# Two attention and expert stages of a four-stage kernel, ordered by sequences instead of by passes over all sequences

### What is the reference?

```python
x = x + ln(delta_rule(ln(x)))                    # first stage
x = x + ln(six_local_attention_layers(ln(x)))    # second stage
x = x + ln(causal_attention(ln(x)))              # third stage
x = x + ln(experts(ln(x)))                       # fourth stage

def causal_attention(x):        # one head, q, k and v by 128x128 weights, scale 1/sqrt(128)
    a = softmax(where(causal, q @ k.T * gamma, -inf))
    return a @ v

def experts(x):                 # 16 experts, top 3, all of them computed for every row
    raw = softmax(x @ gate)
    g = raw * mask_of_top_3(raw)
    g = g / max(sum(abs(g)), 1e-12)
    out = relu(x @ W1[e] + b1[e]) @ W2[e] + b2[e]      # 128 -> 256 -> 128
    return sum_e(g[e] * out[e])
```

### Which lines change?

The third and fourth stage work by sequences. The shift is undone by TensorE straight from XA (a product of the XA slice with half of the identity), so xu goes; one column of XA behind each sequence is set to zero for that. Each normalization (kind 1: the second stage's result, 2: the third stage's input, 3: its result, 4: the fourth stage's input) is done for one sequence, named (kind, sequence), in a begin on VectorE, seeds of the inverse root by Ln and Exp on ScalarE, an end on VectorE, and a write on ScalarE (which was on VectorE); the sums are on GpSimd, but for the last. In the third stage only (1, 0), (1, 1) and (2, 0) stand ahead of the attention of sequence 0; nine others are begun and ended ahead of an attention's first maxima, and their rows are written on ScalarE in pairs between its exponentials. The loops of the third stage are unrolled, and the copy xb goes. In the fourth stage the router, the choice of experts and the biases run for one sequence at a time, and the first two experts take the groups of a sequence before the next sequence's choice. The last pair of experts is normalized and stored by sequences.

```diff
--- before.py
+++ after.py
@@ -270,6 +270,7 @@
...
             pool.memset(XA[:, :, 0:1], 0.0)
+            pool.memset(XA[0:HALF, :, T:T + 1], 0.0)
             step(pool.memset(Zq[:, :, :, :], 0.0))
             Zf = Zq[:, :, :, :].rearrange("p h k c -> p h (k c)")
...
@@ -1573,6 +1574,67 @@
                 layer(l, l < DEPTH - 1)
...
+    def begin(self, dve, step, src, lo, n, waits=()):
+        for q in range(lo, lo + n):
+            for at, s, c in waits:
+                if at == q - lo:
+                    dve.wait_ge(s, c)
+            ins = dve.bn_stats(self.st[:, q, :], src(q))
+        step(ins)
+        for q in range(lo, lo + n):
+            ins = dve.bn_aggr(self.mv[:, q, :], self.st[:, q, :])
+        step(ins)
+        r = slice(lo, lo + n)
+        dve.tensor_scalar(self.var[:, r], self.mv[:, r, 1], LN_EPS, None, ALU.add).then_inc(self.var_ready, 1)
...
+    def seeds(self, act, step, k, lo, n):
+        r = slice(lo, lo + n)
+        act.wait_ge(self.var_ready, k + 1)
+        step(act.activation(self.log[:, r], self.var[:, r], ACT.Ln))
+        step(act.activation(self.seed[:, r], self.log[:, r], ACT.Exp, scale=-0.5))
+        act.activation(self.sq[:, r], self.seed[:, r], ACT.Square).then_inc(self.seeded, 1)
...
+    def end(self, dve, step, k, lo, n):
+        r = slice(lo, lo + n)
+        dve.wait_ge(self.seeded, k + 1)
+        step(dve.tensor_tensor(self.xy[:, r], self.var[:, r], self.sq[:, r], ALU.mult))
+        step(dve.scalar_tensor_tensor(self.r2[:, r], self.xy[:, r], -3.0, self.seed[:, r], ALU.add, ALU.mult))
+        dve.tensor_scalar(self.rstd[:, r], self.r2[:, r], -0.5, None, ALU.mult)
+        step(dve.scalar_tensor_tensor(self.nmr[:, r], self.mv[:, r, 0], 0.5, self.r2[:, r], ALU.mult, ALU.mult))
+        dve.sem_inc(self.rooted, 1)
...
+    def write(self, act, k, src, dst, lo, n, part=None):
+        a, e = part or (0, n)
+        if a == 0:
+            act.wait_ge(self.rooted, k + 1)
+        for q in range(lo + a, lo + e):
+            ins = act.activation(dst(q), src(q), ACT.Identity, bias=self.nmr[:, q:q + 1], scale=self.rstd[:, q:q + 1])
+        if e == n:
+            ins.then_inc(self.written, 1)
+def load_exp_ln(nc, act):
+    act.add_instruction(mybir.InstLoadActFuncSet(act_func_set_id=6, name=nc.get_next_instruction_name(),
+                                                 engine=mybir.EngineType.Activation))
...
+        ORDER = [(1, 0), (1, 1), (2, 0), (1, 2), (1, 3), (2, 1), (2, 2), (3, 0), (2, 3), (4, 0), (3, 1), (3, 2)]
+        BESIDE = [[(1, 2), (1, 3), (2, 1)], [(2, 2), (3, 0)], [(2, 3), (4, 0)], [(3, 1), (3, 2)]]
...
+        behind = lambda b, g: PT[0] if (b, g) == (0, 1) else PA
...
+            pool.wait_ge(x1_in, 16 * B)
+            for kind, b in ADDED:
+                r = slice(b * NJ, (b + 1) * NJ)
+                pool.wait_ge(ln.written, number((kind, b)) + 1)
+                pool.tensor_tensor(X2[:, r, :], X2[:, r, :], Y[:, r, :], ALU.add).then_inc(x_added, 1)
...
+            def unshift(b, g):
+                if 2 * b + g >= 4:
+                    pe.wait_ge(y_copied, 2 * b + g - 3)
                 for u in range(4):
-                    ins = pe.transpose(PT[g % 2][:, u * P:(u + 1) * P], xu[:, g % 2, u * P:(u + 1) * P], identf[:, :])
+                    for h in range(2):
+                        t0, c = g * FG + u * P + h, HALF * h
+                        ins = pe.matmul(front(b, g)[:, u * P + c:u * P + c + HALF], XA[:, b, t0:t0 + P], identf[:, c:c + HALF],
+                                        start=True, stop=True)
+                ins.then_inc(unshifted, 1)
...
+            for b in range(B):
+                unshift(b, 0)
+                unshift(b, 1)
+            pe.wait_ge(y_copied, 2 * B)
+            turn(0, 0)
+            turn(0, 1)
+            pe.wait_ge(w_in, 64)
+            for b in range(B):
+                pe.wait_ge(xnT_ready, 2 * b + 2)
+                if b > 0:
+                    pe.wait_ge(exped, b * NJ)
...
+                        pe.matmul(PS[k][:, h * 512:(h + 1) * 512], w[:, :], xnT[:, b * T + h * 512:b * T + (h + 1) * 512],
+                                  start=True, stop=True).then_inc(projected, 1)
...
+                scores(b, 0)
+                scores(b, 1)
...
+                    turn_p(b, i)
...
+                        scores(b, i + 2)
+                    pv(b, i)
+                    if i == NJ - 2 and b + 1 < B:
+                        turn(b + 1, 0)
+                if b + 1 < B:
+                    turn(b + 1, 1)
...
+            load_exp_ln(nc, act)
+            y_copy(0, 0)
+            y_copy(0, 1)
+            seeds((1, 0))
+            y_copy(1, 0)
+            y_copy(1, 1)
+            write((1, 0))
+            seeds((1, 1))
+            write((1, 1))
+            y_copy(2, 0)
+            y_copy(2, 1)
+            seeds((2, 0))
+            y_copy(3, 0)
+            y_copy(3, 1)
+            write((2, 0))
+            x_copy(0, 0)
+            x_copy(0, 1)
+            for b in range(B):
+                more = b + 1 < B
+                if b > 0:
+                    act.wait_ge(scored, b * NJ)
+                beside = BESIDE[b]
                 for k, dst in enumerate((qT, kT)):
                     for h in range(2):
-                        act.wait_ge(projected, b6 + 2 * k + h + 2)
+                        act.wait_ge(projected, 6 * b + 2 * k + h + 1)
                         act.copy(dst[:, h * 512:(h + 1) * 512], PS[k][:, h * 512:(h + 1) * 512]).then_inc(copied, 1)
+                    if k < len(beside):
+                        seeds(beside[k])
+                if b > 0:
...
+                for n in beside[2:]:
+                    seeds(n)
+                parts = [(n, (a, a + 2)) for n in beside for a in range(0, NJ, 2)]
+                each = -(-len(parts) // (NJ - 2))
...
+                    exp(b, i)
+                    for n, part in parts[i * each:(i + 1) * each]:
+                        write(n, part)
+                if more:
+                    x_copy(b + 1, 0)
+                    x_copy(b + 1, 1)
...
+            for n in ORDER[0:3]:
+                begin(n)
+                end(n)
+            for b in range(B):
+                for n in BESIDE[b]:
+                    begin(n)
+                    end(n)
+                if b == 0:
+                    dve.wait_ge(w_in, 64)
+                maxima(b, 0)
+                maxima(b, 1)
                 for i in range(NJ):
...
+                    block_of(b, i)
...
+        USES = [(b, k) for b in range(B) for k in range(7)]
+        bank = lambda b, k: PT[(7 * b + k) % 2]
...
+        ORDER = [(4, 1), (4, 2), (3, 3), (4, 3)]
+        LNY = lambda b: len(ORDER) + b
+        FIRST = [NG * a + 2 * b + g for b in range(B) for a in range(2) for g in range(2)]
...
+            for b in range(B):
+                if b < B - 1:
+                    sp.wait_ge(y_pool, b + 1)
+                else:
+                    sp.wait_ge(y_dve, 1)
+                sp.dma_start(out_dram[b].rearrange("(j p) d -> p j d", p=P), X3[:, b * NJ:(b + 1) * NJ, :]).then_inc(out_done, 16)
+            sp.wait_ge(out_done, 16 * B)
...
+        @block.gpsimd
+        def _(pool):
+            r = slice((B - 1) * NJ, B * NJ)
+            pool.wait_ge(ln.written, ORDER.index((3, B - 1)) + 1)
+            pool.tensor_tensor(X3[:, r, :], X3[:, r, :], Y[:, r, :], ALU.add).then_inc(x_added, 1)
+            for b in range(B - 1):
+                r = slice(b * NJ, (b + 1) * NJ)
+                pool.wait_ge(ln.written, LNY(b) + 1)
+                pool.tensor_tensor(X3[:, r, :], X3[:, r, :], Y[:, r, :], ALU.add).then_inc(y_pool, 1)
...
+            logit(0)
+            pe.wait_ge(b1_ready, 1)
+            for b in range(B):
+                if b > 0:
+                    turn_x(b)
+                    logit(b)
+                for p in range(4 * b, 4 * b + 4):
+                    up(0, 32, p, FIRST[p])
+                    if p == 4 * b + 3:
+                        turn_g(b)
+                        bias(b)
+                    if p > 0:
+                        down(0, 0, p - 1, FIRST[p - 1])
+            down(0, 0, EG - 1, FIRST[EG - 1])
+            with pe.Fori(1, NE // 2) as i:
...
+            seeds((4, 1))
+            gate_exp(0)
+            first(0)
+            write((4, 1), 0)
+            first(1)
+            write((4, 1), 1)
+            first(2)
+            first(3)
+            g_copy(0)
+            b_copy(0)
+            x_copy(1)
+            seeds((4, 2))
...
+            t, t2, e0 = LASTI * EG, LASTI * 2 * EG, LASTI * 2
+            for k in range(EG):
+                relu(t, t2, e0, k)
+                b = (k - NG) // 2 - 1
+                if k > NG + 1 and k % 2 == 0:
+                    ln.seeds(act, step, LNY(b), b * NJ, NJ)
+                if k > NG + 1 and k % 2 == 1:
+                    ln.write(act, LNY(b), accs, ys, b * NJ, NJ)
+            b = B - 1
+            ln.seeds(act, step, LNY(b), b * NJ, NJ)
```

(208 more changed lines are left out.)

419 lines of the change are left out of this document (176 added, 243 removed).

### What did one profiled run look like?

How to read it: one execution, slowest core, us unless ns; L and a number is a source line. 1 busy time by engine, 2 the same in 40 slices (tenths; PEclk the granted TensorE clock), 3 DMA queues, 4 the chain that set the end, 5 groups by cost and what they waited for, 6 DMA issues and landing times. The chain is left out here.

```text
span 4472.1 us, 106413 instructions
## 1 busy us (share of the span) xinstructions
PE 3775.2 (84%) x39477; PEld 2651.8 (59%) x39477; DVE 3663.9 (82%) x8037; ACT 2719.7 (61%) x5445; POOL 2871.1 (64%) x2901
## 2 busy tenths in 40 slices
PE   1002299999999999999999999999999995669996
PEld 1001177775777657775677747776577753447775
DVE  8988499988999889997999979998899976743334
ACT  1000278875888668885788858887688863223332
POOL 4956299984999579993999839996699930000000
PEclk7555699999999999999999999999999997879998
DMA  0010111110111111111111201111111100000000
GB/s 21 0 19 10 64 35 40 40 60 24 41 41 41 51 34 40 40 40 40 44 40 40 64 23 41 40 40 55 29 40 40 40 16 21 1 7 10 9 9 21
DMA packets 74633, 146.24 MB, mean 33 GB/s; under 512 B 24058, under 2 KB 45748, under 8 KB 72244
## 3 DMA queue, kind: packets, MB, share of 16 engines
q1 hardware_dynamic: 74164, 139.97, 10.7%
HBM read 33.44 MB, written 5.77 MB: 9 GB/s over the span
## 5 line engine op out<-in xcount | busy, mean ns | idle before, releaser
L695 POOL TENSOR_TENSOR b_qk<-b_qk,b_m 128x512 f32<-128x512 f32 x768 | 974.2, 1279 | 312.7 <-DVE b_m L1311 296.1
L702 POOL TENSOR_TENSOR b_qk<-b_qk,b_rn 128x512 f32<-128x512 f32 x768 | 776.8, 1043 | 91.5 <-DVE b_rn L1333 87.7
L788 PE MATMUL b_PQ<-b_wqkv,b_xst 128*128 128x512 f32 x1536 | 792.6, 599 | 39.5 <-POOL b_xst L690 24.0
L1308 DVE TENSOR_TENSOR b_qk<-b_PQ,b_tab 128x512 f32<-128x512 f32 x768 | 529.0, 689 | 103.4 <-ACT b_sq L1074 79.6
L1110 ACT COPY b_PTz<-b_PT 64x512 f32<-64x512 f32 x768 | 444.0, 578 | 236.2 <-PE b_PT L830 231.5
L806 PEld LDWEIGHTS b_PT<-identf,b_qk 128*128 128x128 f32 x3072 | 369.1, 141 | 319.2 <-issue 293.9
L1074 ACT ACTIVATE b_sq<-b_PQ 128x512 f32<-128x512 f32 x768 | 460.6, 600 | 158.7 <-DVE b_ss L1316 102.2
L1311 DVE TENSOR_TENSOR b_m<-b_PQ,b_tab 128x512 f32<-128x512 f32 x768 | 522.9, 681 | 0.0
L1316 DVE TENSOR_REDUCE b_ss<-b_sq 128x8 f32<-128x512 f32 x768 | 503.3, 676 | 0.0
L806 PE MATMUL b_PT<-identf,b_qk 128*128 128x128 f32 x3072 | 471.0, 276 | 4.2 <-ACT b_qTz L1082 2.6
L1082 ACT COPY b_qTz<-b_PT 64x512 f32<-64x512 f32 x768 | 441.2, 575 | 15.4 <-PE b_PT L806 10.8
(11 more groups left out here) (262 smaller groups left out, 7127.2 us busy)
## 6 DMA issues: line engine op xcount, KB each, us to landing
b_VS<-b_V SPq DMA_DIRECT2D x192, 384.0 KB, 3.5
b_VS<-b_V SPq DMA_DIRECT2D x192, 128.0 KB, 3.4
b_wqkv<-in_L_ffn_Wqkv_dram SPq DMA_DIRECT2D x6, 1536.0 KB, 8.0
b_tab<-in_rot_dram SPq DMA_DIRECT2D x6, 1024.0 KB, 8.3
d_w<-in_L_ffn_W_dram SPq DMA_DIRECT2D x32, 128.0 KB, 2.1
b_wo<-in_L_ffn_Wo_dram SPq DMA_DIRECT2D x6, 512.0 KB, 4.1
a_X<-in_L_attn_x_dram SPq DMA_DIRECT2D x1, 2048.0 KB, 7.6
x<-a_X SPq DMA_DIRECT2D x1, 2048.0 KB, 6.7
```

What stands on the lines that cost most here:

```text
L695: pool.tensor_tensor(x, x, m2[:, c % 2, :], ALU.add).then_inc(summed, 1)
L702: pool.tensor_tensor(x, x, rn[:, j % 2, 8 * c:8 * c + 8].unsqueeze(2).broadcast_to([P, 8, DH]), ALU.mult)\
L788: pe.matmul(PQ[c % 2][:, :], xst[:, j % 2, :], wqkv[:, c * 512:(c + 1) * 512], start=True, stop=True)\
L1308: dve.tensor_tensor(qk[:, j % 2, c * 512:(c + 1) * 512].rearrange("p (h d) -> p h d", d=DH), src, ctab, ALU.mult)
```

### What were the times without the change?

| | us |
|---|---|
| time, median of three runs | 4474.15 (4471.35 to 4475.69) |
| the profiled execution's own time | 4473.9 |
| its span in the profile | 4472.1 |

### What happened to the run time?

Change in run time: -1.4%.

| | before | after |
|---|---|---|
| time, median (four runs each), us | 4474.27 (4471.35 to 4475.69) | 4410.61 (4409.65 to 4412.01) |
| ratio, with 95% interval | | 0.9859 (0.9847 to 0.9870) |
| span of the profiled execution, us | 4472.1 | 4409.3 |

The change is worth 63.7 us, where 100 had been forecast. Four stretches of the kernel after, in the view of busy time by stretches (the columns as in the earlier trace rows): the attention, the router with the first pair of experts, the other seven pairs, the tail.

The account below looks back on a forecast made before the run. The prediction took TensorE to bound the expert pairs, and TensorE's waits during normalization to be removable; 34 - 10 + 25 + 33 + 18 = 100 us of gain gave 4374 us, between 4343 and 4410.

Parts of the forecast that it names:

- the front of the third stage: Third stage before ScalarE's first xnT copy: 28 of 55.6 us plus about 6 for turns and copies go; gain 34 us.
- the normalizations behind the attention: Between the attention and the fourth stage: 25 us of normalization leave the path; gain 25 us.
- the router with the first pair of experts: Fourth stage's start: router and first two experts become one stretch, 100 us instead of 133; gain 33 us.
- the tail: Kernel's end: 34.5 us shrink to one sequence's normalization, writes, sum and store, 16 us; gain 18 us.
- the attention's loss: Third stage's attention takes in nine normalizations, 27 us of ScalarE writes partly fitting its idle time; loss of 10 us.
- VectorE's share falls mostly under the projections: Attention: VectorE's part of the nine normalizations was to fall mostly under the projections, within the estimated loss of 10 us.
- these 10 us: Router and first two experts: 10 us for start and gates, added to TensorE's bound of 90, make 100.
- The other seven pairs: Fourth stage's remaining expert pairs: bound by TensorE, busy 450.39 of 450.50 us, they stay; gain 0.
- The way to a slower kernel that the forecast named: TensorE granted 0.59 through attention and first experts, costing some 60 and 50 us, ending near 4484 us; slower given 0.03.

### Why the direction was right and the sum too large

The kernel is 63.7 us faster (4410.61 instead of 4474.27) because stretches in which one engine worked for all four sequences at once, with TensorE idle, are gone or cut to one sequence. By the two traces the front of the third stage gives 30.6 us, the normalizations behind the attention 24.4, the router with the first pair of experts 18.1 and the tail 20.9, together 94. No run undid these parts one by one, nor told the order by sequences from what changed with it (the row writes on ScalarE, the seeds by Ln and Exp); they are read between the same events in both traces. What the attention and the last pair of experts pay for taking the work in, 23.3 and 4.4 us, and a start 3.5 us later that the traces of unchanged code show as well, leave 62.8 us of the span.

The forecast was a gain of 100 us to 4374, with 4343 to 4410 as the range; the time lies just above it. Two terms of the sum failed, the attention's loss (10 us forecast, 23.3 measured) and the gain of the router with the first pair of experts (33 forecast, 18.1 measured); together they are 28 of the 37 us that are missing from the span. Point by point:

- **The front of the third stage, 34 us forecast: the size came out, 30.6, but not by the path of the forecast.** The forecast took half of the time of VectorE's passes over all sequences as what is left, for the first sequence with the second beside it. VectorE is busy for only 14.2 of the 31.4 us there and waits for ScalarE's copies; the copies wait for TensorE's products that undo the shift, which take 26 us at the low clock (3702 to 3728 us, 0.52 granted), and ScalarE's row writes for the first sequence stand behind its copies of the later ones. That the size fits is in part luck. ScalarE's last of these copies, and the writes behind it:

```profile
3728.36 0.58 ACT L1799 COPY Y<-c_PY 128x512 f32<-128x512 f32 x1 [1.70 <-PE c_PY L1716]
3728.84 3.19 ACT L1627 ACTIVATE Y<-X,c_ln_nmr,c_ln_rstd 128x128 f32<-128x128 f32 x8
```

- **The normalizations behind the attention, 25 us: right**, 24.4. **The tail, 18 us: right**, 20.9; one sequence's statistics, seeds, writes, sum and store take 13.8 us.
- **The attention, a loss of 10 us: mis-sized, 23.3, and for the wrong reason.** The step that failed was "VectorE's share falls mostly under the projections", with the row writes on ScalarE as what costs. It is the other way round. With the writes left out alone the attention took 146.2 us, where kernels with the writes took 145.9 to 148.8; with statistics, seeds and ends left out as well it took 129.1. Two normalizations keep VectorE for 8.7 us ahead of a sequence's first scores (3774.6 to 3783.4 us in the second sequence), longer than the projections last, and ScalarE takes the seeds of the second one ahead of its copies of V: the copy whose product was there at 3780.0 us starts at 3782.6, and TensorE waits 3.20 us for it instead of 0.68. The Trainium skill, "TensorE: Matmul & The Clock Gate", section "Architectural detail", says that the queues of ScalarE and VectorE are strictly first in, first out; the trace agrees, the copy starts right behind the last seed. In the first sequence three normalizations stand there, and it takes 40.6 us instead of 31.8: the first exponential comes 4.3 us behind the first scores instead of 1.3, since VectorE is at the third normalization until 3748.7. Some 6.4 us of the loss stay without any normalization, and their cause is open.
- **The router and the first pair of experts, 33 us: mis-sized, 18.1.** The forecast took TensorE's 33.6 and 56.3 us as a bound of 90 and gave 10 us for the start and the gates; the step that failed is these 10 us, with the pair priced at the full clock. Measured were 99 us of work and 18 us of waits. The waits: 5.5 us for copies of the gates (4.57 of them where ScalarE writes eight rows of another normalization first), 5.3 for the choice, 3.0 for the constants, whose loads used to land while VectorE normalized, and 2.5 for the accumulation. The work grew because 56.3 us is the pair at the full clock: the same products took 73.7 us there and 61.5 in a later pair. The stretch took 117.4 us, and 114.3 and 117.1 in two other traces of the same code. With one round of the choice instead of three it took 110.5; with the bias path left out 95.5, where the work removed was 15.5; and with the wait for the choice filled by idle products 112.5, with the third sequence's biases at 2.05 us instead of 3.45 and a granted clock of 0.97 instead of 0.84 in its second half. So waits for other engines, and the low clock that follows them, take what was forecast; that the work alone fills the stretch is ruled out. An order of the same work that was to do without those waits was tried once and took 123.8 us, since it kept each choice behind the biases before it; what the best order would take stays open.
- **The other seven pairs, no change: a miss of 4.4 us.** They were to stay as they were, since TensorE bound them. The last pair takes 60.6 us instead of 56.2, the others 56.05 as before. In it ScalarE writes eight rows in 3.2 us, or takes seeds whose variances come late, ahead of its rectified copies, and TensorE waits for the copies (0.60, 0.45, 0.95 and 1.16 us ahead of four groups of products; the last two are shown).

```profile
4390.23 2.05 PE L2091 MATMUL d_PY<-d_w,d_HT 128*128 128x128 f32 x16 [0.95 <-ACT d_HT L2158]
4393.44 2.05 PE L2091 MATMUL d_PY<-d_w,d_HT 128*128 128x128 f32 x16 [1.16 <-ACT d_HT L2158]
```

(TensorE's timeline at the end of the last pair, kernel after: the bracket is its wait for ScalarE.)

The way to a slower kernel that the forecast named, the low clock all through the attention and the first experts, came true in part: 0.94 and 0.83 were granted there, not 0.59.

### What carries over to other kernels?

Work that moves under another engine's busy time is priced by the place that it takes in its own engine's queue: look at what stands behind it there and who waits for that. Here 29.5 us of writes between exponentials cost 3 us at most, and seeds of 0.6 us ahead of a copy held TensorE for 3.20 us, since their input came late. Where a stretch with long waits becomes one with many short hand-overs, price the products in it at the clock that such a stretch is granted, and look whether loads and copies that a long pass used to hide now come last.

### What did the runs show of the hardware?

TensorE's granted clock fell behind waits much shorter than the stretches of work before them: in the third sequence of the router's stretch, after 14 us of products, a wait of 1.73 us and two of 0.2 us were followed by products at 3.45 and 3.71 us instead of 2.05 and 1.95. It was not so each time: in the fourth sequence of the same trace waits of 1.73 and 0.23 us were followed by biases at 2.05 us and a granted clock of 1.00 (3985.3 to 3993.3 us), and only behind the next wait of 1.03 us was it 0.68 (3993.3 to 3998.6 us). With the 1.73 us of the third sequence filled by products of the identity, the next waits, 0.23 and 1.04 us, were followed by products at 2.05 and 2.02 us; over the third and fourth sequence the granted clock was 0.97, and 0.84 in three traces with the waits unfilled. More work on TensorE, 5.8 us of it, made the stretch 1.8 to 4.9 us shorter than in these three. The Trainium skill, "TensorE: Matmul & The Clock Gate", section "HAM oscillation", tells of a kernel that falls to half its clock at each wait for a load; here the trace shows it, though not each time, at waits for VectorE and ScalarE.
